# One x load and two stores under way in the column stages, first tables dealt out anew, ScalarE's spreads in parts

## The chip, the cores and the metric

The kernel runs on all 8 cores of one Trainium2 chip. Every core has its own eighth of the columns and talks to no other core. The metric is the device time of the slowest core, in microseconds (us).

## What is computed

`x` has 16 channels (M), 2048 rows (T) and 2048 columns (S), in float32. Two layers follow each other, of the same form:

```python
wI = w + eye(M)
ret = einsum('BGMTS,GMN->BGNTS', x, wI)                                        # base
ret += einsum('BGITS,BTGIM->BGMTS', einsum('BGMTS,BTGIM->BGITS', x, qw1), qw2) # by row
ret += einsum('BGITS,BSGIM->BGMTS', einsum('BGMTS,BSGIM->BGITS', x, kw1), kw2) # by column
ret += x * qdd (by row) + x * kdd (by column)
```

So each row t has a 16x16 matrix (base, rank 2 of qw1 and qw2, diagonal qdd), each column s has one too (kw1, kw2, kdd), and a layer is the sum of both products.

## The kernel before

**Tiles.** A core has 256 columns. A tile is 64 pairs of columns (all 128 columns of a block) by half of the rows, 8 MB of x. There are four: (row set 0, block 0), (0, 1), (1, 1), (1, 0). Of a tile 128 partitions hold 16 channels by 4 lanes by 2 halves. `inner` and `outer` are its two SBUF buffers; `outer` is 88 pairs long, so tile t+1 finds 24 pairs (6 chunks of 4 pairs) free while tile t is there, and needs the place of 10 chunks of tile t.

**Phases.** Each tile goes through `ORDER` = k0, q0, q1, k1: column products of layer 0, row products of layer 0, rows of layer 1, columns of layer 1. A phase is 32 groups of 4 matrices. A group is 8 matmuls of 64x64 by 128 into one of 7 PSUM banks, then an evacuation of 128x512: ScalarE copies k0 and q1 (line 543), VectorE adds q0 and k1 to what is in SBUF (line 514). `rounds` (lines 68 to 73) fixes one order for all engines: 32 rounds of k0 of tile 0; then for each tile a row stage (q0 with q1 three groups behind, 35 rounds) and a column stage (k1 of the tile with k0 of the next one group behind, 33 rounds; 32 rounds of k1 alone for the last tile). TensorE takes the groups in this order and waits ahead of a round for all that the round needs (lines 566 to 575), among it the x chunk of the k0 group; a chunk of 4 pairs (512 KB) serves two groups.

**Weights.** The 16x16 matrices lie in `q_table` and `k_table`. 16 of them, a step, are spread to block form in `ring` (two slots for each of the streams `own` = k0, q0 and `swap` = q1, k1) one step ahead of their use. VectorE spreads all steps of `own` and the even ones of `swap` in one instruction (line 483), ScalarE the odd ones of `swap` in four, one for each lane, in a row (line 530), all at the first group of the step before.

**Tables.** `items` (line 114) deals out the building from factors loaded by DMA. VectorE has 7 items: the first, third and fourth step of `k_table` directly (`first` 0, 2, 3) and four `piece` items, each a column table's sixteenth that is saved to DRAM in `columns` (`save`, line 370) and read back broadcast into `k_table` (`load_columns`, line 375). GpSimd has `first` 1 and the 16 `rows` items of row set 0 in order of use, then the 16 of row set 1. `MAKES` says after which group of k0 VectorE makes its next item. An item's factors are loaded by `load_factors`, which waits until the item 3 (GpSimd) or 4 (VectorE) before it is built. VectorE's factors lie in the end of `outer`, in the place of the last `EARLY_CHUNKS` chunks of tile 1.

**SyncE** issues nearly all DMAs in program order (lines 387 to 458): the x loads of tile 0 with factors, saves and one table load between them; then, in the row stage of each tile, factors for GpSimd, the 6 x loads of the next tile that find room, and the tables of the next phase; in the column stage the loop of lines 451 to 456:

```python
for n, c in enumerate(leaving):                  # 16 chunks
    store(tile, c)                               # waits for k1's group, 2 DMAs of 256 KB
    if n >= 2 and tile < LAST and n - 2 < CHUNKS - free:
        load_x(tile + 1, coming[free + n - 2])   # waits for the store of that place
```

A load waits (line 327) until the store that frees its place has landed: the load after store n needs store n-2.

Of the kernel before, what the change touches and what calls it, by code (L numbers as in the profile page):

```python
# [10 lines left out]
P = 128  # L11
LAYERS = 2
# [29 lines left out]
DIRECT = 4  # L42
MAKES = {4: 3, 12: 4, 16: 5, 20: 6}
EARLY_CHUNKS = 4
# [9 lines left out]
def build(nc, x, base, q_factors, k_factors, out):  # L54
# [56 lines left out]
    def first_matrix(tile, ph, s):  # L111
        return SIDE - STEP * (s + 1) if backwards(tile, ph) else STEP * s

    items = {
        "dve": [("first", 0), ("piece", (0, 0)), ("first", 2), ("first", 3)] + [
            ("piece", (layer, bl)) for layer, bl in ((1, 0), (0, 1), (1, 1))],
        "pool": [("first", 1)] + [("rows", (s, layer, r)) for s in range(LANE_SETS) for r in range(STEPS)
                                  for layer in range(LAYERS)],
    }

    with ExitStack() as ctx:
# [20 lines left out]
        sizes = {"factors": DEPTHS["dve"] * STEP * FACTORS, "diag": STEP * M, "pieces": 2 * STEP * M, "ident": P}  # L142
# [6 lines left out]
        pieces = early_part("pieces").rearrange("p (i r n) -> p i r n", i=2, r=STEP)  # L149
        factors = {"dve": early_part("factors").rearrange("p (i r f) -> p i r f", i=DEPTHS["dve"], r=STEP), "pool": pool_factors}  # L150
        dve_diag = early_part("diag").rearrange("p (r n) -> p r n", r=STEP)
# [43 lines left out]
        def piece_at(i):  # L195

            return sum(kind == "piece" for kind, _ in items["dve"][:i])

        def built_by(b, kind, what):
            return built[b], items[b].index((kind, what)) + 1  # L200
# [34 lines left out]
        def table_wait(eng, tile, ph, s):  # L235
            if ph[0] == "q":
                eng.wait_ge(*built_by("pool", "rows", (TILES[tile][0], LAYER[ph], s)))
            elif (tile, ph) == (0, "k0") and s < DIRECT:
                eng.wait_ge(*built_by("pool" if s == 1 else "dve", "first", s))
            else:  # L240
                part = first_matrix(tile, ph, s) * 2 // SIDE
                direct = (LAYER[ph], part) == (0, 0)
                eng.wait_ge(k_loaded[LAYER[ph]][part], (k_loads(tile) - direct) * 16)
# [22 lines left out]
        def make(eng, b, i):  # L266
# [9 lines left out]
            elif kind == "piece":  # L276
                entries = pieces[:, piece_at(i) % 2, :, :]
# [5 lines left out]
            diag, rest = (entries, second[:, :, 0, :]) if b == "pool" else (dve_diag, entries)  # L283
# [4 lines left out]
            if kind == "piece" and piece_at(i) >= 2:  # L288
                eng.wait_ge(saved[piece_at(i) - 2], 32)
# [43 lines left out]
        def _(sp):  # L333
# [6 lines left out]
            def load_x(tile, c):  # L340
# [6 lines left out]
                if tile == 1 and c >= CHUNKS - EARLY_CHUNKS:  # L347
                    for n in range(LAYERS * BLOCKS):
                        sp.wait_ge(saved[n], 32)
# [17 lines left out]
            def save(n):  # L367
                i = next(i for i, o in enumerate(items["dve"]) if o[0] == "piece" and piece_at(i) == n)
                layer, bl = items["dve"][i][1]
                sp.wait_ge(built["dve"], i + 1)  # L370
                for half in range(HALVES):
                    sp.dma_start(columns[layer, bl, half].rearrange("m (s f) -> (m s) f", s=E),
                                 pieces[:, n % 2, :, :].rearrange("p r n -> p (r n)")).then_inc(saved[n], 16)
# [16 lines left out]
            load_factors(sp, "dve", 2)  # L390
            load_x(0, 1)
            load_factors(sp, "pool", 1)
            for half in range(HALVES):
                sp.dma_start(base_sb[half * HALF:(half + 1) * HALF, :, :],
                             base.rearrange("l (p s) n -> s p l n", s=LANE_SETS)[0]).then_inc(base_loaded, 16)
            load_x(0, 2)
            load_factors(sp, "dve", 3)
            load_x(0, 3)
            save(0)
            load_x(0, 4)  # L400
            load_factors(sp, "pool", 2)
            load_x(0, 5)
            load_factors(sp, "dve", 4)
            load_x(0, 6)
            load_columns(0, "k0", 1, SIDE // 2, SIDE)
            load_x(0, 7)
            load_factors(sp, "pool", 3)
            load_factors(sp, "dve", 5)
            load_x(0, 8)
            load_x(0, 9)  # L410
            load_factors(sp, "pool", 4)
# [234 lines left out]
```

## Time and profile before

| | us |
|---|---|
| median of 3 runs | 433.95 (433.19 to 434.54) |
| profiled execution | 428.93 |
| its span, core 0 (slowest) | 427.1 |
| spans of the 8 cores | 416.7 to 427.1 |
| busy in core 0's span: TensorE, VectorE, ScalarE, GpSimd | 320.8, 290.9, 216.5, 126.0 |

All stages are seen well in VectorE's evacuations on core 0: k0 of tile 0 until 61.3; row stages from 61.3, 160.5, 255.0 and 347.4; column stages from 108.5, 202.4, 299.2 and 388.5 us. Times below are of core 0, from the start of its span. The page is read thus: busy shares say how much an engine works; idle time is listed with what ended it; "issue" is idle time that nothing in the profile explains.

### The profile page before, as it was taken

Reading aid. Unit: us, or ns where it says so; the run is one execution under the profiler, and the core shown is the slowest. Engines: PE = TensorE matmul, PEld = TensorE weight load, DVE = VectorE, ACT = ScalarE, POOL = GpSimd, SP = SyncE. Lnnn points to the kernel's source line nnn. Section 1 sums busy time; section 2 is a strip of 40 time slices with the busy share of each in tenths; the row PEclk is TensorE's granted clock in tenths of the full one; section 3 lists DMA queues with packets and bytes.
Section 4 is the critical chain, followed back from the end, with each engine's and each line's share of the span. In section 5 each row is a group of like instructions: output and inputs, shape, how many; then the busy total and the mean of one; then the engine's idle time right before and its main releaser. Section 6 shows DMA issues by size and latency. Waiting matters only on the chain.

```text
span 427.1 us, 18250 instructions; the slowest of 8 cores (416.7 to 427.1 us)
## 1 busy us (share of the span) xinstructions
PE 320.8 (75%) x8248; PEld 300.8 (70%) x8248; DVE 290.9 (68%) x386; ACT 216.5 (51%) x386; POOL 126.0 (30%) x170
## 2 busy tenths in 40 slices
PE   7575789767975877987946669399956796989990
PEld 7565688656874776977845568398845685879990
DVE  4726449647864749696965469478975775987880
ACT  1233467455744534676843437367844544774420
POOL 2533778994000000999154367000000000000000
PEclk9989999898989869899999999989998998999997
DMA  7999995381599978554799997700699992003998
GB/s 152 251 244 263 293 320 143 121 243 61 128 285 306 308 215 236 147 159 130 188 309 312 300 334 231 228 5 3 156 288 313 301 270 66 4 3 85 250 249 209
DMA packets 84700, 86.58 MB, mean 203 GB/s; under 512 B 12560, under 2 KB 79120, under 8 KB 84624
## 3 DMA queue, kind: packets, MB, share of 16 engines
q1 hardware_dynamic: 83584, 85.14, 70.3%
q8 instruction: 65, 1.06, 1.0%
q10 hardware_dynamic: 1040, 0.29, 0.3%
q14 instruction: 11, 0.09, 0.1%
HBM read 50.81 MB, written 34.60 MB: 200 GB/s over the span
## 4 chain that ended last, share of the span: by engine, by line
PE 41%; DMA 19%; issue 13%; DVE 10%; SPq 7%; POOL 7%; ACT 1%; POOLq 0%; DVEq 0%
PE prod L587 41%; DMA outer<-x_tiles 9%; DMA pool_factors<-q_factors 5%; DVE ring_own L483 3%; SPq L363 3%; DVE inner L514 2%; POOL pool_factors L287 2%; DVE outer L514 2%; DMA out_tiles<-outer 2%; POOL q_table L301 2%; SPq L351 2%; POOL q_table L306 1%; DMA columns<-outer 1%; DMA outer<-k_factors 1%; POOL q_table L294 1%
## 5 line engine op out<-in xcount | busy, mean ns | idle before, releaser
L587 PE MATMUL prod<-outer,ring_own 64*64 64x128 f32 x4096 | 268.9, 284 | 53.8 <-issue 22.5
L587 PE MATMUL prod<-inner,ring_swap 64*64 64x128 f32 x4096 | 264.4, 283 | 40.4 <-DMA outer<-x_tiles 27.6
L587 PEld LDWEIGHTS prod<-outer,ring_own 64*64 64x64 f32 x4096 | 246.0, 139 | 64.6 <-issue 38.3
L587 PEld LDWEIGHTS prod<-inner,ring_swap 64*64 64x64 f32 x4096 | 244.8, 138 | 49.3 <-issue 34.5
L543 ACT ACTIVATE inner<-prod 128x512 f32<-128x512 f32 x128 | 75.4, 599 | 111.5 <-PE prod L587 111.3
L514 DVE TENSOR_TENSOR outer<-prod,outer 128x512 f32<-128x512 f32 x128 | 85.9, 688 | 60.2 <-PE prod L587 59.7
L514 DVE TENSOR_TENSOR inner<-prod,inner 128x512 f32<-128x512 f32 x128 | 83.8, 686 | 29.4 <-PE prod L587 28.5
L543 ACT ACTIVATE outer<-prod 128x512 f32<-128x512 f32 x128 | 73.6, 601 | 59.1 <-PE prod L587 58.9
L287 POOL TENSOR_TENSOR pool_factors<-pool_factors 128x512 f32<-128x512 f32 x33 | 35.1, 1063 | 133.2 <-DMA pool_factors<-q_factors 123.6
L483 DVE TENSOR_TENSOR ring_own<-k_table,mask 128x1024 f32<-128x1024 f32 x32 | 38.8, 1212 | 13.3 <-DMA k_table<-columns 7.4
L483 DVE TENSOR_TENSOR ring_own<-q_table,mask 128x1024 f32<-128x1024 f32 x32 | 38.8, 1212 | 9.7 <-POOL q_table L306 7.9
L530 ACT ACTIVATE ring_swap<-k_table,same_e 128x256 f32<-128x256 f32 x64 | 36.5, 726 | 14.5 <-PE prod L587 14.5
L530 ACT ACTIVATE ring_swap<-q_table,same_e 128x256 f32<-128x256 f32 x64 | 37.5, 754 | 8.6 <-POOL q_table L306 4.3
L297 POOL TENSOR_TENSOR pool_factors<-pool_factors 128x256 f32<-128x256 f32 x33 | 25.6, 776 | 0.0
L301 POOL TENSOR_TENSOR q_table<-q_table,base_sb 128x256 f32<-128x256 f32 x32 | 24.1, 754 | 0.0
L306 POOL TENSOR_TENSOR q_table<-pool_factors,q_table 128x256 f32<-128x256 f32 x32 | 22.3, 697 | 4.6
L294 POOL TENSOR_TENSOR q_table<-same_m,pool_factors 128x256 f32<-128x256 f32 x32 | 21.1, 659 | 0.0
L483 DVE TENSOR_TENSOR ring_swap<-q_table,mask 128x1024 f32<-128x1024 f32 x16 | 19.4, 1212 | 1.1 <-POOL q_table L306 1.0
L483 DVE TENSOR_TENSOR ring_swap<-k_table,mask 128x1024 f32<-128x1024 f32 x16 | 19.4, 1211 | 0.0
L287 DVE TENSOR_TENSOR outer<-outer 128x512 f32<-128x512 f32 x7 | 5.1, 724 | 7.7 <-DMA outer<-k_factors 7.7
L562 PE MATMUL prod<-outer 128*128 128x128 f32 x56 | 7.9, 312 | 1.5 <-POOL outer L464 1.5
L562 PEld LDWEIGHTS prod<-outer 128*128 128x128 f32 x56 | 7.7, 227 | 1.5 <-POOL outer L464 1.5
(22 smaller groups left out, 18.5 us busy)
## 6 DMA issues: line engine op xcount, KB each, us to landing
outer<-x_tiles SPq DMA_DIRECT2D x64, 512.0 KB, 7.8
out_tiles<-outer SPq DMA_DIRECT2D x128, 256.0 KB, 5.8
pool_factors<-q_factors SPq DMA_DIRECT2D x32, 280.0 KB, 6.9
k_table<-columns SPq DMA_DIRECT2D x11, 512.0 KB, 9.1
columns<-outer SPq DMA_DIRECT2D x8, 128.0 KB, 6.3
outer<-k_factors SPq DMA_DIRECT2D x6, 140.0 KB, 6.6
outer<-k_factors SPq DMA_DIRECT2D x3, 280.0 KB, 9.5
outer<-k_factors ACTq DMA_DIRECT2D x1, 280.0 KB, 4.9
```

Source lines behind the costliest of these rows:

```text
L287: eng.tensor_tensor(second, second, first, ALU.mult).then_inc(multiplied_out[b], 1)
L294: eng.tensor_tensor(diag, same[:, :].rearrange("p (o n) -> p o n", o=1).broadcast_to([P, STEP, M]), of_diag, ALU.mult).then_inc(multiplied ...
L297: eng.tensor_tensor(rest, second[:, :, 0, :], second[:, :, 1, :], ALU.add).then_inc(summed[b], 1)
L301: eng.tensor_tensor(diag, diag, base_sb[:, layer, :].rearrange("p (o n) -> p o n", o=1).broadcast_to([P, STEP, M]), ALU.add).then_inc(summ ...
L306: eng.tensor_tensor(entries, rest, diag, ALU.add).then_inc(built[b], 1)
L363: sp.dma_start(there[h * HALF:(h + 1) * HALF], outer[half * HALF:(half + 1) * HALF, first:first + CHUNK_PAIRS, :, :].rearrange("p a t w -> ...
L483: dve.tensor_tensor(*spread_all(stream, at, mask)).then_inc(filled[stream]["dve"], 1)
L514: dve.tensor_tensor(there, products(*group), there, ALU.add).then_inc(dve_evac, 1)
L530: last = act.activation(ring[stream][:, at % RINGS, :, :, e], table_of(*streams[stream][at]), ACT.Copy, scale=same_e[:, e:e + 1])
L543: act.activation(tile_of(*group), products(*group), ACT.Copy).then_inc(act_evac, 1)
L562: pe.matmul(prod[:, j % BANKS, 0, :], ident, ident, start=True, stop=True)
L587: last = pe.matmul(prod[there * HALF:(there + 1) * HALF, bank(*group), j, :], ring[stream][rows, at % RINGS, one - first_matrix(tile, ph, ...
```

## The change

- `STORE_LEAD` = 2: in the column loop of every tile but the last, store n waits until store n-2 has landed.
- `LOAD_LAG` = 3: the first x load of the loop comes after store 3 and not after store 2, and each further one waits until the x load before it has landed.
- `DIRECT` = 2: VectorE makes only `first` 0, then `piece` (0, 0), then four `rows` items (steps 0 and 3 of both layers). GpSimd makes `first` 1, the other twelve `rows` items of row set 0, then the three other pieces, then row set 1. Steps 2 and 3 of k0's table are now read back from `columns`, as steps 4 to 7 were.
- Pieces are built in `k_table`'s layer 1 half (`piece_place`). The three saves of GpSimd's pieces and the table load for k1 of tile 0 move from k0 of tile 0 to the end of its row stage, behind the x loads; the table load waits for all four saves. The order of factor loads among the x loads of tile 0 is new. `EARLY_CHUNKS` is 3.
- ScalarE's four spread instructions of a step come as 1, 2 and 1, after the first, second and third group of the step before (`SHARES`).

```diff
-DIRECT = 4
-MAKES = {4: 3, 12: 4, 16: 5, 20: 6}
-EARLY_CHUNKS = 4
+DIRECT = 2
+LOAD_LAG = 3
+STORE_LEAD = 2
+SHARES = {0: ((0,),), 1: ((1, 2),), 2: ((3,),)}
+MAKES = {4: 2, 8: 3, 12: 4, 16: 5}
+EARLY_CHUNKS = 3
...
+    pieces = [(0, 0), (1, 0), (0, 1), (1, 1)]
+    by_vector = (0, 3)
     items = {
-        "dve": [("first", 0), ("piece", (0, 0)), ("first", 2), ("first", 3)] + [
-            ("piece", (layer, bl)) for layer, bl in ((1, 0), (0, 1), (1, 1))],
-        "pool": [("first", 1)] + [("rows", (s, layer, r)) for s in range(LANE_SETS) for r in range(STEPS)
-                                  for layer in range(LAYERS)],
+        "dve": [("first", 0), ("piece", (0, 0))] + [
+            ("rows", (0, layer, r)) for r in by_vector for layer in range(LAYERS)],
+        "pool": [("first", 1)] + [
+            ("rows", (0, layer, r)) for r in range(STEPS) if r not in by_vector for layer in range(LAYERS)] + [
+            ("piece", piece) for piece in pieces[1:]] + [
+            ("rows", (s, layer, r)) for s in range(1, LANE_SETS) for r in range(STEPS) for layer in range(LAYERS)],
     }
...
             def load_columns(tile, ph, part, lo, hi):
                 layer, bl = LAYER[ph], TILES[tile][1]
-                sp.wait_ge(saved[piece_at(items["dve"].index(("piece", (layer, bl))))], 32)
+                sp.wait_ge(saved[pieces.index((layer, bl))], 32)
+                if (tile, ph) == (0, "k1"):
+                    for n in range(len(pieces)):
+                        sp.wait_ge(saved[n], 32)
...
             load_x(0, 5)
+            load_columns(0, "k0", 0, DIRECT * STEP, SIDE // 2)
+            load_columns(0, "k0", 1, SIDE // 2, SIDE)
...
             for tile in range(len(TILES)):
-                if new_table(tile):
-                    if tile:
-                        wait_phase_spread(sp, tile - 1, "k1")
+                if tile and new_table(tile):
+                    wait_phase_spread(sp, tile - 1, "k1")
                     load_table(tile, "k1")
...
                     for n in range(sent, free):
                         load_x(tile + 1, coming[n])
+                    if tile == 0:
+                        for n in range(1, len(pieces)):
+                            save(n)
+                        load_table(tile, "k1")
                     if new_table(tile + 1):
                         wait_phase_spread(sp, tile, "k0")
                         load_table(tile + 1, "k0")
...
                 for n, c in enumerate(leaving):
+                    if tile < LAST and n >= STORE_LEAD:
+                        sp.wait_ge(stored[leaving[n - STORE_LEAD]], (tile + 1) * 32)
                     store(tile, c)
-                    if n >= 2 and tile < LAST and n - 2 < CHUNKS - free:
-                        load_x(tile + 1, coming[free + n - 2])
+                    if n >= LOAD_LAG and tile < LAST and n - LOAD_LAG < CHUNKS - free:
+                        if n > LOAD_LAG:
+                            sp.wait_ge(x_loaded[(tile + 1) % 2][coming[free + n - LOAD_LAG - 1]], (tile + 1) // 2 * 16 + 16)
+                        load_x(tile + 1, coming[free + n - LOAD_LAG])
...
-                for group in some:
-                    for stream, at in next_spreads(*group):
-                        spread(stream, at)
-                    if group == (0, "k0", GROUPS - 1):
+                for tile, ph, n in some:
+                    for stream, at in next_spreads(tile, ph, n - n % STEP_GROUPS):
+                        for lanes in SHARES.get(n % STEP_GROUPS, ()):
+                            spread(stream, at, lanes)
+                    if (tile, ph, n) == (0, "k0", GROUPS - 1):
                         spread("swap", 1)
```

## Rows read from the trace of the kernel before

**Rows 1.** Windows by stage: busy us (count) per engine, granted clock, DMA share, GB/s
```profile
0.00:61.00 61.00, 41.65 (x585) 39.19 (x587) 29.87 (x44) 20.67 (x35) 29.47 (x42) 0.97 0.98 253
61.00:108.00 47.00, 36.57 (x1027) 34.16 (x1025) 33.83 (x44) 26.71 (x48) 36.20 (x49) 0.93 0.49 147
108.00:160.00 52.00, 39.20 (x1029) 36.50 (x1027) 33.83 (x44) 26.30 (x49) 0.00 (x0) 0.87 0.87 255
160.00:202.00 42.00, 35.68 (x1033) 33.37 (x1032) 33.91 (x44) 26.74 (x50) 28.70 (x38) 0.96 0.59 171
202.00:254.00 52.00, 33.89 (x1017) 30.90 (x1015) 34.29 (x44) 26.46 (x48) 21.69 (x30) 0.97 0.95 281
...
299.00:347.00 48.00, 34.47 (x1024) 31.73 (x1018) 34.29 (x44) 26.72 (x48) 0.00 (x0) 0.96 0.92 273
```

**Rows 2.** Waits, 299 to 347 us: total us, times, longest
```profile
PE prod L587 <- DMA outer<-x_tiles: 11.8, 8, 2.8
```

**Rows 3.** Chain of work, 316 to 345 us: start, us, what
```profile
328.70 7.86 DMA out_tiles<-outer
...
336.58 7.64 DMA outer<-x_tiles
```

**Rows 4.** Chain of work, 110 to 165 us
```profile
128.70 1.74 issue
...
131.65 2.30 ACT ring_swap L530 x4
```

**Rows 5.** SyncE's issues in the three loaded column stages: start, us issuing
```profile
118.62 1.18 SPq L351 DMA_DIRECT2D outer<-x_tiles  x1
...
212.81 0.97 SPq L351 DMA_DIRECT2D outer<-x_tiles  x1
...
307.47 0.61 SPq L351 DMA_DIRECT2D outer<-x_tiles  x1
...
309.89 1.13 SPq L351 DMA_DIRECT2D outer<-x_tiles  x1
...
336.58 0.68 SPq L351 DMA_DIRECT2D outer<-x_tiles  x1
```

**Rows 6.** VectorE's first evacuation of row stages 1, 2 and 3
```profile
160.51 0.69 DVE L514 TENSOR_TENSOR inner<-prod,inner 128x512 f32<-128x512 f32 x1 [1.36 <-PE prod L587]
...
255.02 0.69 DVE L514 TENSOR_TENSOR inner<-prod,inner 128x512 f32<-128x512 f32 x1 [1.21 <-PE prod L587]
...
347.39 0.69 DVE L514 TENSOR_TENSOR inner<-prod,inner 128x512 f32<-128x512 f32 x1 [1.18 <-PE prod L587]
```

**Rows 7.** DMA issues, median us to landing: 77:79, 191:192, 307:308, 309:340, 110:111
```profile
outer<-x_tiles SPq DMA_DIRECT2D x1, 512.0 KB, 3.7
...
outer<-x_tiles SPq DMA_DIRECT2D x1, 512.0 KB, 5.1
...
outer<-x_tiles SPq DMA_DIRECT2D x1, 512.0 KB, 5.8
...
outer<-x_tiles SPq DMA_DIRECT2D x9, 512.0 KB, 7.6
...
out_tiles<-outer SPq DMA_DIRECT2D x1, 256.0 KB, 3.2
```

**Rows 8.** Waits, 61 to 108 us
```profile
DVE ring_own L483 <- POOL q_table L306: 7.9, 3, 3.4
```

**Rows 9.** Chain: GpSimd's items 9 and 10 begin; VectorE's timeline: spread for k0, tile 1
```profile
68.98 1.07 POOL pool_factors L287
...
73.06 1.08 POOL pool_factors L287
...
101.12 1.21 DVE L483 TENSOR_TENSOR ring_own<-k_table,mask 128x1024 f32<-128x1024 f32 x1
```

**Rows 10.** GpSimd's groups, 62 to 101 us: busy us, mean ns
```profile
L301 POOL TENSOR_TENSOR q_table<-q_table,base_sb 128x256 f32<-128x256 f32 x10 | 7.3, 735 | 0.0
```

**Rows 11.** DMA issues, 90.6 to 91 us: median us to landing
```profile
k_table<-columns SPq DMA_DIRECT2D x1, 512.0 KB, 8.0
```

More of the change, by code:

```diff
@@ L193, in wait_phase_spread, with built_by, piece_place @@
                 eng.wait_ge(*filled_by(stream, at))
-        def piece_at(i):
-            return sum(kind == "piece" for kind, _ in items["dve"][:i])
-        def built_by(b, kind, what):
+        def built_by(kind, what):
+            b = next(b for b in items if (kind, what) in items[b])
             return built[b], items[b].index((kind, what)) + 1
+        def piece_place(piece):
+            first = pieces.index(piece) * STEP
+            return k_table[:, 1, first:first + STEP, :]
         def base_of(tile):
@@ L236, in table_wait @@
             if ph[0] == "q":
-                eng.wait_ge(*built_by("pool", "rows", (TILES[tile][0], LAYER[ph], s)))
+                eng.wait_ge(*built_by("rows", (TILES[tile][0], LAYER[ph], s)))
             elif (tile, ph) == (0, "k0") and s < DIRECT:
-                eng.wait_ge(*built_by("pool" if s == 1 else "dve", "first", s))
+                eng.wait_ge(*built_by("first", s))
             else:
                 part = first_matrix(tile, ph, s) * 2 // SIDE
-                direct = (LAYER[ph], part) == (0, 0)
-                eng.wait_ge(k_loaded[LAYER[ph]][part], (k_loads(tile) - direct) * 16)
+                eng.wait_ge(k_loaded[LAYER[ph]][part], k_loads(tile) * 16)
         def table_of(tile, ph, s):
@@ L276, in make @@
             elif kind == "piece":
-                entries = pieces[:, piece_at(i) % 2, :, :]
+                entries = piece_place(what)
             else:
@@ L280, in make @@
                 entries = q_table[:, layer, r * STEP:(r + 1) * STEP, :]
-            diag, rest = (entries, second[:, :, 0, :]) if b == "pool" else (dve_diag, entries)
+            diag, rest = entries, second[:, :, 0, :]
             eng.wait_ge(*factors_there(b, i))
@@ L347, in load_x @@
                 if tile == 1 and c >= CHUNKS - EARLY_CHUNKS:
-                    for n in range(LAYERS * BLOCKS):
-                        sp.wait_ge(saved[n], 32)
+                    sp.wait_ge(built["dve"], len(items["dve"]))
                 first = base_of(tile) + c * CHUNK_PAIRS
@@ L367, in save @@
             def save(n):
-                i = next(i for i, o in enumerate(items["dve"]) if o[0] == "piece" and piece_at(i) == n)
-                layer, bl = items["dve"][i][1]
-                sp.wait_ge(built["dve"], i + 1)
+                layer, bl = pieces[n]
+                sp.wait_ge(*built_by("piece", pieces[n]))
                 for half in range(HALVES):
                     sp.dma_start(columns[layer, bl, half].rearrange("m (s f) -> (m s) f", s=E),
-                                 pieces[:, n % 2, :, :].rearrange("p r n -> p (r n)")).then_inc(saved[n], 16)
+                                 piece_place(pieces[n]).rearrange("p r n -> p (r n)")).then_inc(saved[n], 16)
             def load_columns(tile, ph, part, lo, hi):
                 layer, bl = LAYER[ph], TILES[tile][1]
-                sp.wait_ge(saved[piece_at(items["dve"].index(("piece", (layer, bl))))], 32)
+                sp.wait_ge(saved[pieces.index((layer, bl))], 32)
+                if (tile, ph) == (0, "k1"):
+                    for n in range(len(pieces)):
+                        sp.wait_ge(saved[n], 32)
                 some = columns[layer, bl].rearrange("h m (r o) -> (h m) r o", o=M)[:, lo:hi]
@@ L521, in _, with spread @@
                         spread("swap", 0)
-                        spread("swap", 1)
         @block.scalar
         def _(act):
-            def spread(stream, at):
+            def spread(stream, at, lanes=range(LANES)):
                 if spreader(stream, at) == "act":
-                    ready_to_spread(act, stream, at)
-                    for e in range(LANES):
+                    if lanes[0] == 0:
+                        ready_to_spread(act, stream, at)
+                    for e in lanes:
                         last = act.activation(ring[stream][:, at % RINGS, :, :, e], table_of(*streams[stream][at]),
                                               ACT.Copy, scale=same_e[:, e:e + 1])
-                    last.then_inc(filled[stream]["act"], 1)
+                    if lanes[-1] == LANES - 1:
+                        last.then_inc(filled[stream]["act"], 1)
             load_factors(act, "dve", 1)
```

41 lines of the change are left out of this document (17 added, 24 removed).

## The prediction

> **What bounds the kernel now.** I read the windows by stage first [rows 1]. Every stage but the first does the same work on VectorE, 33.8 to 34.3 us, and that is the largest load of one engine apart from TensorE's 34 to 39. The reader is to set the length of each stage against it: the row stage of tile 1 takes 42 us, but k0 of tile 0 takes 61, the row stage of tile 0 47, and the three loaded column stages 52, 52 and 48. In these column stages the DMA share is 0.87, 0.95 and 0.92, in the row stages half of that. So some 10 us in each column stage stand beside full DMA engines.
>
> Then the waits of such a stage [rows 2]: TensorE waits 11.8 us for x. And the chain [rows 3], where the loop shows itself: a store takes 7.9 us to land, the x load that needs its place is issued 0.02 us later and takes 7.6 us. This is a ring of six free chunk places (TensorE, evacuation, store, load, and round again), in which both DMA legs are long because the engines are full. In the column stage of tile 0 the chain shows another wait ahead of x: "issue", 1.7 us in the row that stands here, five such pieces of 1.6 to 3.2 us in the stage, and pieces of ScalarE's spread of 2.3 us, of which there are two [rows 4]. In the row stage of tile 0 VectorE waits 7.9 us for GpSimd's tables [rows 8].
>
> **The column loop, the largest term.** Before, the x loads of tile 3 are issued from 307.47 to 336.58 us, ten of them, one each 3.23 us [rows 5], and each takes a median of 7.6 us to land (the fourth of [rows 7]); so two or more are always under way, and the time of one is hidden behind the next. After, each waits for the one before: the pace is the landing time L of one load itself, plus the restart, which is 0.02 to 0.05 us [rows 3], 0.5 us for nine. What was latency beside other work goes on the path that sets the end, since TensorE already waits for x there.
>
> The first load of the loop moves behind store 3, which is the slot of the second load before: 118.6, 212.8 and 309.9 us in the three stages [rows 5]. From the slot ten landings follow, 10L + 0.5, and then the last two rounds and the hand-over to the row stage: in tile 2 the last load is issued at 336.58, lands 7.6 later at 344.2, and the row stage begins at 347.4 [rows 5 to 7], that is 3.2 us. So the next row stage begins at slot + 10L + 3.7, against 160.5, 255.0 and 347.4 before [rows 6].
>
> The trace has no load under these conditions (alone of its kind, with at most two stores beside it, every core busy in the same way). The nearest rows [rows 7]: 3.7 us with almost nothing beside it; 5.1 us with a factor load just ahead and one x load behind; 5.8 us for the first load of a column stage, with stores ahead and behind and a second load after it. The steady state after the change has a store issued right behind each load, and the store ahead mostly landed, since a half store alone takes 3.2 us. I take 4.4, the middle of the first two rows, and keep 3.7 and 5.8 as ends.
>
> - L = 4.4: 118.6 + 47.7 = 166.3 (+5.8), 212.8 + 47.7 = 260.5 (+5.5), 309.9 + 47.7 = 357.6 (+10.2): together +21.5 us.
> - L = 3.7: 40.7 instead of 47.7, so 7.0 less each: +0.5 us in all.
> - L = 5.1: +42.5 us. L = 5.8: +63.5 us.
>
> Tile 2's stage loses most, as it was the quickest. The stages of tile 0 and 1 carry 3 and 5 factor loads of 280 KB instead of none and 8; they go behind a load and ahead of the store, in time when the DMA engines would be idle: nothing, with 1 us either way. The "issue" pieces of tile 0 are in its 160.5 already; they can go, because TensorE then has more time per chunk, but x would be what is late. The limit on stores costs nothing: a store that waits for its second predecessor has two periods of over 4 us, more than the 5.8 us of a transfer in company. Behind SyncE's new waits are queued stores and GpSimd's factors; the stores free places three loads ahead, so they aren't late.
>
> The Trainium skill ("DMA: Bandwidth & Descriptors", section "Anatomy of one DMA — SWDGE (gpsimd) path") puts a DMA at a fixed 2.0 us plus its bytes at 436 GB/s, and under "Latency and other measured facts" says that the fixed part shrinks with lighter HBM load. An estimate from it is 3.2 us for 512 KB; the sum by it would be 5 us less in each stage than at 3.7, some -14 us in all, a gain. The row for a load nearly alone is 3.7, so the trace doesn't bear it out so far.
>
> **Tile 0: tables.** GpSimd's item takes 4.1 us [rows 9] and paces the row stage. Four row items go to VectorE, which has idle time in k0 of tile 0 (29.9 us busy of 61 [rows 1]), so the row tables are some 16 us earlier and the 7.9 us of waits go. What is late next: the column tables. Three pieces follow GpSimd's twelve row items, each 4.1 - 0.7 = 3.4 us, as they lack the addition of the base [rows 10]. In the profile before GpSimd's eighth item after `first` ends at 69.0; the new order has its factor loads one place earlier in SyncE's list and no table loads ahead of them, worth 5 us or so, and this is item 8 of 15: 69 - 5 + 4 x 4.1 + 3 x 3.4 = 90.6 us at the end of the last piece. Then two half saves (1.3 us issuing, 3.2 landing [rows 7]), 95; then four table loads in a row, of which VectorE's spread at group 28 of q0 needs the third. One takes 8.0 us behind two x loads [rows 11]; the third of four I put at 7 us: 102. Before, this spread ran at 101.1 [rows 9]. So the gain of the row tables is given back at the column tables, and the k0 stage's own saving (its factor loads come in longer pieces; 0 to -3 us) is swallowed by the same wait. What follows the spread is a little shorter, as no row table is late any more: I take -1 us, with -8 (the 5 us by which this row stage exceeds tile 1's, and 3 of k0) and +5 as ends. Step 2 of k0 now waits for a save and a load, perhaps until 28 us instead of 24; x is what k0 lives on until 57 us, and TensorE catches up: 0, at most +2.
>
> **ScalarE's spreads.** The same number of instructions, four to a step, only dealt over three groups. ScalarE has 26 to 27 us of work per stage [rows 1]. The two 2.3 us pieces in the chain of tile 0's columns halve [rows 4], but x is late there after the change: 0, between -2 and +2 (the last lane comes one round before the step's use).
>
> **Sum.** +21.5 - 1 = +20.5 us on the profiled execution: 428.9 + 20.5 = 449.4. Its time is 5.0 us below the median of the runs shown; on the median that is 433.95 + 20.5 = 454.5 us.
>
> **Rivals.**
> - *Loads land as if alone, and the tables come in time (faster).* The full queue is what makes a load take 7.6 us; with a short one it takes 3.7, and the pace of the loop stays near the old one: +0.5. If then the column tables land before 92 us, the row stage of tile 0 shrinks to tile 1's length, -8. For it: DMA shares of 0.9 leave no idle time to lose, and "issue" may be short as well. Against: the pace before is 3.2 us, below any landing time in the trace, and the tables' sum above. Time: 433.95 - 7.5 = 426.5. It decides from L under 3.9. By the skill's figure of above it would be about 412. Chance 0.12.
> - *The two cancel:* L near 3.8 and -1 to -3 from the tables: 434, within 0.3%. Chance 0.05.
> - *Stores share the engines with the one load, as in the first load of a stage:* L = 5.8 and +63.5: 496 us; at L = 5.1, 475. For it: all eight cores do the same at that time. Against: there a second load was under way. Chance 0.15 for over 472.
> - *The change doesn't do what it says,* as x loads in the loop were already held by stores: not so, since 7.6 us of landing at one issue each 3.2 us is more than two under way.
>
> **How the numbers follow.** My forecast (L of 3.9 to 5.0, slower) has 0.68: 439 to 472 us. Faster by over 0.3% 0.12, within 0.3% (about what a measurement of this kernel can tell from no change) 0.05, slower 0.83. The range reaches from 437 to 472 and leaves out most of the faster case and the slow end.
>
> **What would show it.** Right: in columns x loads are issued one each 4.4 us and land after 4.3 to 4.5; the DMA share there falls to 0.75 or so; TensorE's waits for x grow to 17 us or more per stage; the row stages of tiles 1 and 2 keep their lengths; GpSimd's tables vanish from VectorE's waits in tile 0, and `k_table` from `columns` comes in for them. Wrong: column stages of 48 us or less, landings under 3.7 us, or a row stage of tile 0 under 42 us.

## The result and the profile after

The changed kernel takes 466.12 us (median of 5 runs, 461.55 to 467.98) against 433.19 us for the kernel before; the ratio is 1.0853, with a 95% interval of 1.0766 to 1.094. That is some 37 us more by the ratio. Ratios here compare runs in the faster of the two states that executions of this kernel fall into, with runs of the kernel before made beside them (its medians were 429.5 to 431.2 us in the experiments), while times are medians of all runs, so a ratio is not the quotient of two times shown. I had forecast 20.5 us more and a range of 437 to 472 us: the sign is right, the size too small by nearly half.

First the windows by stage of the changed kernel, on core 4, the slowest (columns as in [rows 1]; the stages end later, so the windows are its own):

```profile
0.00:59.00 59.00, 44.97 (x595) 43.64 (x597) 33.10 (x45) 21.23 (x36) 35.36 (x49) 0.91 0.94 253
59.00:107.00 48.00, 36.82 (x1032) 34.05 (x1031) 33.44 (x45) 27.84 (x49) 25.61 (x34) 0.93 0.50 147
107.00:172.00 65.00, 42.35 (x1026) 38.56 (x1020) 34.54 (x45) 27.16 (x47) 4.05 (x6) 0.79 0.74 217
172.00:214.00 42.00, 33.64 (x1022) 31.03 (x1022) 33.97 (x44) 27.55 (x49) 36.22 (x49) 1.00 0.56 171
214.00:279.00 65.00, 41.15 (x1037) 37.39 (x1033) 34.62 (x45) 28.05 (x48) 20.07 (x27) 0.82 0.78 226
...
323.00:386.00 63.00, 39.91 (x1020) 36.44 (x1013) 34.36 (x44) 27.49 (x48) 0.00 (x0) 0.84 0.73 212
```

VectorE's work per stage is the same, the row stages of tile 0 and 1 are 48 and 42 us (47 and 42 before), and the three loaded column stages have gone from 52, 52 and 48 us to 65, 65 and 63. The DMA share in them has fallen from 0.87, 0.95 and 0.92 to 0.74, 0.78 and 0.73. The engines are less full and the stage is longer: the loads are held back ahead of the engines. The granted clock there is lower too (0.79 to 0.84 against 0.87 to 0.97), and TensorE has longer pauses; what the clock itself adds isn't separated here.

Why, the chain of work says, in the column stage of tile 2, 340 to 366 us (start, us, what), where before it went over stores and loads in turn [rows 3]:

```profile
334.15 6.58 DMA outer<-x_tiles
340.73 0.02 issue
340.75 5.47 DMA outer<-x_tiles
346.22 0.02 issue
346.24 3.95 DMA outer<-x_tiles
350.19 0.02 issue
350.20 3.68 DMA outer<-x_tiles
353.89 0.02 issue
353.90 5.77 DMA outer<-x_tiles
```

Landing, 0.02 us, landing: one load behind the other without a gap. The SyncE timeline of the same stage has the first and the last of the ten issues (start, us issuing), answering to [rows 5]:

```profile
334.15 0.75 SPq L354 DMA_DIRECT2D outer<-x_tiles  x1
...
376.05 0.37 SPq L354 DMA_DIRECT2D outer<-x_tiles  x1
```

(376.05 - 334.15) / 9 = 4.66 us a load, where it was 3.23. The waits of the stage, answering to [rows 2], and then the DMA issues with their median landing from 334 to 335 us and from 340 to 377 us, answering to [rows 7]:

```profile
PE prod L600 <- DMA outer<-x_tiles: 18.5, 9, 3.7
```

```profile
outer<-x_tiles SPq DMA_DIRECT2D x1, 512.0 KB, 6.6
...
outer<-x_tiles SPq DMA_DIRECT2D x9, 512.0 KB, 4.0
```

A load lands in 4.0 us instead of 7.6, which looks good in a table by line, and this stage is 15 us longer, since nothing is hidden behind it any more.

Tile 0. The timeline of VectorE at the end of the row stage, answering to [rows 9], has the wait that I had set in place of GpSimd's:

```profile
99.50 1.22 DVE L495 TENSOR_TENSOR ring_own<-k_table,mask 128x1024 f32<-128x1024 f32 x1 [3.86 <-DMA k_table<-columns]
```

The spread that ran at 101.1 us runs at 99.5, and the column stage begins at 107.0 instead of 108.5.

To compare all runs I take the stages' lengths from VectorE's and ScalarE's first evacuations, as medians of the 8 cores (us; of cores 0 to 3 for e12, whose other cores ran longer; "pace" is the time from one x load to the next in the column loops of tiles 0, 1 and 2, the last column the time from a column stage's start to its first x load):

```
                        k0  row0  col0  row1  col1  row2  col2  row3  col3   pace             first load
before                49.3  47.5  50.6  41.9  53.0  43.1  49.0  39.2  28.7   3.36 3.59 3.24    7.5  7.7  8.3
after                 45.9  47.5  63.2  41.9  64.2  44.1  60.4  40.4  28.7   4.79 5.00 4.54   11.1 11.2 11.1
no load wait (e1)     46.5  48.8  56.9  41.7  55.5  44.4  53.7  40.6  28.7   3.90 3.76 3.58   11.1 11.1 11.1
only load wait (e2)   49.5  47.4  61.4  41.7  65.4  42.7  60.0  38.1  28.7   4.97 5.53 4.72    7.5  7.9  8.2
two loads (e3)        45.8  47.9  55.2  41.8  55.6  44.3  52.3  40.4  28.7   3.74 3.80 3.49   11.1 11.1 11.1
old columns (e4)      45.8  48.4  53.0  41.5  53.7  43.2  50.0  40.7  28.7   3.50 3.56 3.20    8.7  8.7  9.0
only tables (e5)      45.5  49.5  52.9  40.7  52.1  41.4  48.9  38.5  28.7   3.61 3.62 3.23    8.1  7.9  8.3
only spreads (e6)     49.0  48.4  51.1  42.0  52.9  45.5  50.9  40.5  28.7   3.31 3.56 3.24    8.7  8.7  9.3
only store limit (e7) 49.0  47.4  50.3  41.7  53.2  43.0  48.4  37.9  28.7   3.47 3.70 3.32    8.1  8.2  8.3
only later slot (e8)  48.6  47.9  52.2  43.4  56.6  42.3  51.9  38.1  28.7   3.50 3.84 3.50    9.9 10.1  9.9
tables, limit (e9)    46.3  47.8  51.2  42.9  51.8  42.9  49.1  37.6  28.7   3.59 3.70 3.39    8.7  7.8  8.3
spreads in two (e10)  48.6  48.5  49.6  42.2  53.1  43.5  50.2  38.6  28.7   3.32 3.51 3.23    7.6  8.4  8.5
k0 table first (e11)  46.0  45.4  52.2  42.8  52.6  41.4  48.9  37.3  28.7   3.65 3.67 3.33    8.7  8.1  8.2
only two loads (e12)  49.4  47.5  49.9  40.8  51.6  42.8  47.9  38.6  28.7   3.45 3.66 3.34    7.5  7.7  8.3
```

From before to after, the three loaded column stages (col0 to col2) grow by 35.2 us in sum (152.6 to 187.8), and all other stages shrink by 1.2 (249.7 to 248.5). By stage, the loss is in the column stages.

### The profile page after: what moved, and what is told of

It is laid out like the page before. It is cut to its first block, busy times and chain, and to the rows that moved or that the text cites. A ratio compares the mean times of both kernels' runs of the same rounds, so it can differ in the third digit from the quotient of the medians.

```text
span 463.5 us, 18300 instructions; the slowest of 8 cores (451.8 to 463.5 us)
## 1 busy us (share of the span) xinstructions
PE 337.1 (73%) x8248; PEld 313.7 (68%) x8248; DVE 294.8 (64%) x386; ACT 224.1 (48%) x386; POOL 121.3 (26%) x162
## 4 chain that ended last, share of the span: by engine, by line
DMA 40%; PE 28%; issue 8%; POOL 8%; DVE 7%; ACT 6%; SPq 2%; POOLq 0%; DVEq 0%
DMA outer<-x_tiles 31%; PE prod L600 28%; DMA pool_factors<-q_factors 5%; ACT ring_swap L541 3%; POOL pool_factors L293 3%; DVE ring_own L495 2%; DVE inner L525 2%; DMA columns<-k_table 2%; DMA k_table<-columns 2%; ACT outer L555 2%; DVE outer L525 1%; POOL q_table L305 1%; DMA outer<-k_factors 1%; POOL q_table L310 1%; POOL q_table L298 1%
## 5 line engine op out<-in xcount | busy, mean ns | idle before, releaser
L600 PE MATMUL prod<-inner,ring_swap 64*64 64x128 f32 x4096 | 277.0, 290 | 77.2 <-DMA outer<-x_tiles 58.3
L600 PEld LDWEIGHTS prod<-inner,ring_swap 64*64 64x64 f32 x4096 | 252.7, 142 | 89.6 <-issue 59.5
L600 PE MATMUL prod<-outer,ring_own 64*64 64x128 f32 x4096 | 282.2, 292 | 39.3 <-issue 12.1
L600 PEld LDWEIGHTS prod<-outer,ring_own 64*64 64x64 f32 x4096 | 256.6, 144 | 50.1 <-issue 18.0
L555 ACT ACTIVATE outer<-prod 128x512 f32<-128x512 f32 x128 | 77.5, 606 | 65.1 <-PE prod L600 65.0
L541 ACT ACTIVATE ring_swap<-k_table,same_e 128x256 f32<-128x256 f32 x64 | 42.0, 735 | 14.5 <-PE prod L600 14.5
L541 ACT ACTIVATE ring_swap<-q_table,same_e 128x256 f32<-128x256 f32 x64 | 44.5, 758 | 0.0
L298 POOL TENSOR_TENSOR q_table<-same_m,pool_factors 128x256 f32<-128x256 f32 x28 | 19.1, 681 | 51.4 <-DVE ring_own L495 51.4
L305 POOL TENSOR_TENSOR q_table<-q_table,base_sb 128x256 f32<-128x256 f32 x28 | 21.2, 756 | 0.2 <-DVE base_sb L514 0.2
L310 POOL TENSOR_TENSOR q_table<-pool_factors,q_table 128x256 f32<-128x256 f32 x28 | 19.6, 699 | 4.0
```

The lines of the kernel that those rows point to most:

```text
L298: eng.tensor_tensor(diag, same[:, :].rearrange("p (o n) -> p o n", o=1).broadcast_to([P, STEP, M]), of_diag, ALU.mult).then_inc(multiplied ...
L305: eng.tensor_tensor(diag, diag, base_sb[:, layer, :].rearrange("p (o n) -> p o n", o=1).broadcast_to([P, STEP, M]), ALU.add).then_inc(summ ...
L310: eng.tensor_tensor(entries, rest, diag, ALU.add).then_inc(built[b], 1)
L541: last = act.activation(ring[stream][:, at % RINGS, :, :, e], table_of(*streams[stream][at]), ACT.Copy, scale=same_e[:, e:e + 1])
L555: act.activation(tile_of(*group), products(*group), ACT.Copy).then_inc(act_evac, 1)
L600: last = pe.matmul(prod[there * HALF:(there + 1) * HALF, bank(*group), j, :], ring[stream][rows, at % RINGS, one - first_matrix(tile, ph, ...
```

## The experiments

My theory (A): one x load at a time sets the pace. Its rivals: the limit on stores, the later first load, the spreads or the tables.

### The wait between loads

e1, the changed kernel without it:

```diff
-                        if n > LOAD_LAG:
-                            sp.wait_ge(x_loaded[(tile + 1) % 2][coming[free + n - LOAD_LAG - 1]], (tile + 1) // 2 * 16 + 16)
```

> The changed kernel with one thing undone: an x load in the column loop no longer waits for the x load before it. First load still behind store 3, stores still at most two under way, tables and spreads as changed. Theory A (one load at a time sets the pace, about 5 us each in the changed kernel's trace, ten per stage): the three loaded column stages go from 63 to 65 us back to 48 to 53, time 430 to 437 us. Rival B (the limit on stores, or the later first load, cost as much or more): stays above 450 us.

Measured: 444.0 us, ratio to before 1.0323 (1.0249 to 1.0396). The column stages fall from 187.8 to 166.1 us in sum, and not to the 152.6 of before. The wait is the largest part: taking it out gives back 5.3 of the 8.5 points. But 3% remains that A alone doesn't explain; neither number of the expectation was met.

e2, the kernel before with it, and nothing else:

```diff
                     if n >= 2 and tile < LAST and n - 2 < CHUNKS - free:
+                        if n > 2:
+                            sp.wait_ge(x_loaded[(tile + 1) % 2][coming[free + n - 3]], (tile + 1) // 2 * 16 + 16)
                         load_x(tile + 1, coming[free + n - 2])
```

> The kernel before with one thing added: in the column loop an x load waits until the x load before it has landed. Loads still begin behind store 2, stores are not limited further, tables and spreads as before. Theory A: this alone makes most of the loss, column stages of 60 to 64 us, each a little shorter than in the changed kernel as the first load goes 2.4 us earlier: 458 to 466 us. Rival B (the loss needs the limit on stores or the new tables too): under 445 us.

Measured: 460.29 us, ratio 1.07 (1.0652 to 1.0748), column stages of 61.4, 65.4 and 60.0 us. This wait alone, in the kernel before, costs 7.0%. On every core the next load is issued 0.02 us (median) after the last one has landed. The SyncE timeline, core 7, tile 2, has the issues 3.97 and 4.99 us apart:

```profile
342.80 0.37 SPq L351 DMA_DIRECT2D outer<-x_tiles  x1
343.22 1.24 SPq L363 DMA_DIRECT2D out_tiles<-outer  x2
346.77 0.37 SPq L351 DMA_DIRECT2D outer<-x_tiles  x1
347.19 1.24 SPq L363 DMA_DIRECT2D out_tiles<-outer  x2
351.76 0.37 SPq L351 DMA_DIRECT2D outer<-x_tiles  x1
```

e3 and e12 change the dose: two loads under way, in the changed kernel and in the kernel before.

```diff
-                        if n > LOAD_LAG:
-                            sp.wait_ge(x_loaded[(tile + 1) % 2][coming[free + n - LOAD_LAG - 1]], (tile + 1) // 2 * 16 + 16)
+                        if n > LOAD_LAG + 1:
+                            sp.wait_ge(x_loaded[(tile + 1) % 2][coming[free + n - LOAD_LAG - 2]], (tile + 1) // 2 * 16 + 16)
```

> The changed kernel with two x loads under way instead of one: a load waits for the last but one. Theory A: with two under way the pace is half a landing time; landings of 6 to 7 us give 3.0 to 3.5 us each, that is the pace of the kernel before, 430 to 438 us. A rival reading of A, in which landing times grow in proportion to what is under way (engines full): landing near 10 us, no gain over the changed kernel, above 455 us.

Measured: 442.71 us, ratio 1.0329 (1.0276 to 1.0382), above the 430 to 438 that I expected and the same as without any wait (e1), pace 3.74, 3.80 and 3.49 us with landings of 6.7 to 7.1.

```diff
                     if n >= 2 and tile < LAST and n - 2 < CHUNKS - free:
+                        if n > 3:
+                            sp.wait_ge(x_loaded[(tile + 1) % 2][coming[free + n - 4]], (tile + 1) // 2 * 16 + 16)
                         load_x(tile + 1, coming[free + n - 2])
```

> The kernel before with only a limit of two x loads under way in the column loop. Theory A by its dose: one load alone costs its whole landing time per chunk (4.6 us), two cost half of it; landings of 7 us give 3.5 us a chunk, that is the old pace: 0.99 to 1.01 of before. Rival: any wait between loads costs a good part of the 7%: over 1.02.

Measured: 428.31 us, ratio 0.9937 (0.9891 to 0.9983). One load under way costs 7%, two under way cost nothing. So it is the step from two to one that costs, as the pace of one is a whole landing.

### What else is in the 3%

e4, the changed kernel with the column loop of before:

```diff
-LOAD_LAG = 3
+LOAD_LAG = 2
...
-                    if tile < LAST and n >= STORE_LEAD:
-                        sp.wait_ge(stored[leaving[n - STORE_LEAD]], (tile + 1) * 32)
...
-                        if n > LOAD_LAG:
-                            sp.wait_ge(x_loaded[(tile + 1) % 2][coming[free + n - LOAD_LAG - 1]], (tile + 1) // 2 * 16 + 16)
```

> The changed kernel with the column loop of the kernel before (no wait for the last load, no wait for the last but one store, first load behind store 2); tables and spreads as changed. Theory: the tables and spreads give almost nothing, column stage of tile 0 begins at 106 to 108 us: 430 to 434 us, within 1% of the kernel before. Rival: they are worth 5 us or more, hidden in the changed kernel by the column stages: under 428 us, or they cost, over 438 us.

Measured: 435.33 us, ratio 1.0126 (1.008 to 1.0173): slower than before, a little outside what I expected of it. The k0 stage is 3.5 us shorter, and the stages behind it are longer, the last row stage by 1.5. Tables and spreads together cost 1.3%, in spite of the shorter k0 stage. The next four runs do one part each, on the kernel before.

e5, only the tables: `items`, `DIRECT`, `MAKES`, `EARLY_CHUNKS`, `piece_place`, SyncE's order in tile 0 and the moved saves as in the change.

```diff
-SHARES = {0: ((0,),), 1: ((1, 2),), 2: ((3,),)}
+SHARES = {0: ((0, 1, 2, 3),)}
```

(and the column loop as in e4)

> The kernel before with only the tables dealt out anew (items, saves, order of loads in tile 0); column loop and ScalarE's spreads as before. In the run with tables and spreads new, the stages were k0 45.8 (49.3 before), row 0 48.4 (47.5), column stages 53.0, 53.7, 50.0 (50.6, 53.0, 49.0), last row stage 40.7 (39.2), medians of the cores. Theory C (the tables give back in row stage 0 what k0 gains, and the spreads cost about 1 us in each later stage): this one is 426 to 430 us, 0 to 1% faster than before. Rival D (the tables cost, by the factor loads they move into column stage 0): over 432 us, the column stage of tile 0 at 53 us as there.

Measured: 427.53 us, ratio 0.996 (0.9914 to 1.0005). The gain of 3.8 us in k0 is there (45.5 against 49.3), and 2.0 are given back in the row stage of tile 0 and 2.3 in the column stage after it. The waits of the row stage, core 4, 60 to 110 us, name the new one:

```profile
DVE ring_own L491 <- DMA k_table<-columns: 7.0, 1, 7.0
```

e6, only the spreads:

```diff
+SHARES = {0: ((0,),), 1: ((1, 2),), 2: ((3,),)}
...
-                    for e in range(LANES):
+                    for e in lanes:
...
-                for group in some:
-                    for stream, at in next_spreads(*group):
-                        spread(stream, at)
+                for tile, ph, n in some:
+                    for stream, at in next_spreads(tile, ph, n - n % STEP_GROUPS):
+                        for lanes in SHARES.get(n % STEP_GROUPS, ()):
+                            spread(stream, at, lanes)
```

> The kernel before with only ScalarE's four spread instructions dealt out over three groups. Theory C: the last lane comes after the third group, so TensorE waits for it or for ScalarE's late evacuation at the start of odd steps, 1 us or so in each of seven stages: 1 to 2% slower, 434 to 438 us, row stages 40 to 41 us in tile 3 instead of 39. Rival D: no difference, within 0.5% of before.

Measured: 439.43 us, ratio 1.0189 (1.0126 to 1.0252). A part that I had costed at nothing makes 1.9%. The waits of TensorE for ScalarE's `outer` and `ring_swap` over the span from 10 us on, first of the kernel before (core 0), then of e6 (core 5):

```profile
PEld prod L587 <- ACT outer L543: 2.2, 4, 1.4
...
PEld prod L587 <- ACT ring_swap L530: 0.8, 2, 0.4
```

```profile
PEld prod L591 <- ACT outer L546: 18.6, 17, 2.6
...
PE prod L591 <- ACT outer L546: 13.9, 10, 2.4
...
PEld prod L591 <- ACT ring_swap L532: 10.3, 10, 1.5
...
PE prod L591 <- ACT ring_swap L532: 7.7, 8, 1.2
```

And ScalarE's timeline at the begin of a step in the last row stage, first of the kernel before, then of e6 (start, us from the first's start to the last's end, count):

```profile
363.32 2.36 ACT L530 ACTIVATE ring_swap<-q_table,same_e 128x256 f32<-128x256 f32 x4
365.44 2.16 ACT L543 ACTIVATE outer<-prod 128x512 f32<-128x512 f32 x4
```

```profile
362.44 0.77 ACT L532 ACTIVATE ring_swap<-q_table,same_e 128x256 f32<-128x256 f32 x1
363.07 0.60 ACT L546 ACTIVATE outer<-prod 128x512 f32<-128x512 f32 x1
363.56 1.29 ACT L532 ACTIVATE ring_swap<-q_table,same_e 128x256 f32<-128x256 f32 x2
364.65 0.63 ACT L546 ACTIVATE outer<-prod 128x512 f32<-128x512 f32 x1
365.18 0.74 ACT L532 ACTIVATE ring_swap<-q_table,same_e 128x256 f32<-128x256 f32 x1
```

Four spreads in a row take 2.36 us, as they overlap each other. In e6 the last lane has two more evacuations ahead of it and ends at 365.92, 3.48 us after the first began. The chain of e6 has TensorE's next work right behind it:

```profile
364.85 0.43 ACT outer L546
365.29 0.73 issue
366.01 3.15 PE prod L591 x95
```

The chain names the evacuation that ended at 365.28 us, 0.73 us before TensorE goes on. The last lane ended at 365.92, 0.09 us before it, and the program lets TensorE into the next step only then. So part of what the profile puts down to `outer` is the spread's. Counted over all steps (medians of the cores): TensorE starts within 0.16 us of the end of the last lane, after a pause, in 4 of ScalarE's 32 steps in the kernel before and in 22 to 23 of them in e6, and the pauses ahead of these starts add up to 2.7 and 24.2 us.

e10 asks which of the two it is, any split or the late end (the rest of the edit as in e6):

```diff
+SHARES = {0: ((0, 1),), 1: ((2, 3),)}
```

> The kernel before with ScalarE's four spread instructions in two parts of two, after the first and second group, so that the last lane comes one group earlier than in the change and two pairs still run back to back. Theory H (what costs is the late end of the spread and the lost overlap of neighbours): under 1.01 of before, TensorE's waits for ring_swap under 8 us in sum, against 18 in the run with three parts. Rival I (any split costs the same, since an evacuation between spreads is what delays): 1.015 to 1.02 as with three parts.

Measured: 433.15 us, ratio 1.0014 (0.9966 to 1.0062). Split in two, with the end one group earlier, the spreads cost nothing. The waits of TensorE, core 2:

```profile
PEld prod L591 <- ACT ring_swap L532: 1.9, 5, 0.9
...
PE prod L591 <- ACT ring_swap L532: 0.7, 1, 0.7
...
PEld prod L591 <- ACT outer L546: 0.4, 1, 0.4
```

So a split as such isn't the fault. From the start of the first lane to the end of the last it is 2.3 us in the kernel before, 2.9 in e10 and 3.8 in e6 (medians of the steps, then of the cores), and TensorE starts right behind the last lane in 12 to 13 of 32 steps of e10, after pauses of 8.2 us in sum. This points to the late end. e10 has one part less and the earlier end at the same time; a run with all four lanes after the third group, which would separate them, wasn't made.

e7, only the limit on stores:

```diff
                 for n, c in enumerate(leaving):
+                    if tile < LAST and n >= 2:
+                        sp.wait_ge(stored[leaving[n - 2]], (tile + 1) * 32)
                     store(tile, c)
```

> The kernel before with only the limit on stores in the column loop: store n waits until store n-2 has landed. My forecast put this at nothing. In the run that had the limit and the later first load but no wait between loads, loads were issued each 3.75 us, against 3.4 before. Theory E (a store then blocks the loads behind it in SyncE's program, so the limit slows the loads too): 1 to 2.5% slower, 434 to 440 us, x loads issued each 3.6 us or more. Rival F (the later first load makes all of that): within 0.5% of before.

Measured: 428.67 us, ratio 0.9927 (0.9886 to 0.9967). Theory E, that the limit slows the loads and costs time, is gone: the pace of the loads is 3.47, 3.70 and 3.32 us, hardly slower than before, and their median landing falls by 0.6 to 1.1 us (7.35, 7.47 and 6.95 us against 8.16, 8.55 and 7.56, medians of the cores).

e8, only the later slot:

```diff
-                    if n >= 2 and tile < LAST and n - 2 < CHUNKS - free:
-                        load_x(tile + 1, coming[free + n - 2])
+                    if n >= 3 and tile < LAST and n - 3 < CHUNKS - free:
+                        load_x(tile + 1, coming[free + n - 3])
```

> The kernel before with only the later slot of the x loads: the first one of the loop behind store 3 and not store 2, and so on. Theory: all ten loads come one slot of 2.4 to 3.4 us later, and TensorE waits for x: two to three us in each of three stages, up to 9 us in all, 434 to 438 us. Rival F: it makes all of the rest, also a slower pace of the loads (3.7 us each): over 438 us. Rival G: the engines are full anyway, so a later start is caught up by quicker landings: within 0.5% of before.

Measured: 438.35 us, ratio 1.0155 (1.0103 to 1.0207), just above the 434 to 438 that I expected, the column stages 1.6, 3.6 and 2.9 us longer. A later start isn't caught up; the first load comes 1.6 to 2.4 us later, and the pace is 0.1 to 0.3 us a load slower as well.

The five parts alone add up to 7.0 + 1.55 + 1.89 - 0.73 - 0.4 = 9.3%, against 8.5% (7.7 to 9.4) for all together. Without the wait between loads the other four add up to 2.3%, and e1, which has them together, measured 3.2% (2.5 to 4.0). How the parts act on each other is not separated by these runs.

### Better than both?

e9, tables and the limit on stores, neither of which cost anything alone:

```diff
-LOAD_LAG = 3
+LOAD_LAG = 2
...
-SHARES = {0: ((0,),), 1: ((1, 2),), 2: ((3,),)}
+SHARES = {0: ((0, 1, 2, 3),)}
...
-                        if n > LOAD_LAG:
-                            sp.wait_ge(x_loaded[(tile + 1) % 2][coming[free + n - LOAD_LAG - 1]], (tile + 1) // 2 * 16 + 16)
```

> The two parts of the change that cost nothing by the runs so far, together: tables dealt out anew (ratio 0.996 alone) and the limit on stores (0.993 alone), with the loads of the column loop and ScalarE's spreads as before. If they add up: 0.985 to 0.995 of before, 425 to 429 us. Rival: the limit on stores gains only by chance of the chip, 0.995 to 1.003.

Measured: 429.88 us, ratio 0.9945 (0.9899 to 0.9992). No better than the limit alone.

e11, the same as e9, and besides, the table that VectorE waits for comes first:

```diff
-    pieces = [(0, 0), (1, 0), (0, 1), (1, 1)]
+    pieces = [(0, 0), (0, 1), (1, 0), (1, 1)]
...
-                        for n in range(1, len(pieces)):
-                            save(n)
-                        load_table(tile, "k1")
-                    if new_table(tile + 1):
+                        save(1)
+                        save(2)
+                        wait_phase_spread(sp, tile, "k0")
+                        load_table(tile + 1, "k0")
+                        save(3)
+                        load_table(tile, "k1")
+                    elif new_table(tile + 1):
```

> As the run with tables and the limit on stores, but at the end of row stage 0 the table that VectorE waits for first (k0 of tile 1) is built, saved and loaded first, ahead of k1's table of tile 0. Theory (the gain of the row tables is given back at the column tables): the wait of VectorE for k_table in row stage 0, 7 us in the slowest core of the run with the tables alone, shrinks by 3 us or more and the time with it: 0.980 to 0.990 of before. Rival: k1's table becomes late in its place, no difference to the run beside it.

Measured: 427.38 us, ratio 0.9978 (0.9922 to 1.0033), not the 0.980 to 0.990 that I expected. The wait itself is gone; row from the waits of core 4, 60 to 110 us:

```profile
DVE ring_own L496 <- DMA k_table<-columns: 0.4, 1, 0.4
```

The row stage of tile 0 is 45.4 us instead of 47.8, the column stage after it 52.2 instead of 51.2. In the profiled execution something of it arrives, but its timed runs don't tell it from e9 or from the kernel before. Whether it gains anything stays open. The versions whose interval lies below 1 are e7, e9 and e12, by 0.73, 0.55 and 0.63%. Three small differences among so many comparisons are weak evidence, and e11, which has the limit on stores too, doesn't repeat them. No version here is shown to be better than the kernel before.

## Why the prediction was right in sign and too small

- **What bounds the kernel** held: the full DMA engines and TensorE's wait for x in the column stages. All of the loss is there.
- **The loads' pace becomes L plus a restart** held to the digit: 0.02 us between a landing and the next issue, one load after another through the stage. The step of the prediction that failed in size is the term L: I took 4.4 us as the middle of 3.7 and 5.1. Measured in the changed kernel, core 4: (168.7 - 118.1) / 10 = 5.1, (275.7 - 225.7) / 10 = 5.0 and (381.7 - 334.2) / 10 = 4.75 us, from the first issue to the last landing. The median row of 4.0 us would have misled here too: the sum goes by the mean, and in it are a first load of 6.6 us and three others of 5.5 to 5.8. With L as measured, 0.7 + 0.6 + 0.35 us more on ten loads, the sum of +21.5 becomes +38, and the three stages of the two traces differ by 12.9, 11.9 and 15.2, that is 40 us. These are the slowest cores of the two executions; over all cores the medians are 4.8, 4.9 and 4.5 us, which gives +32, against 35.2 measured. The row of 5.8 us, the first load of a column stage, was the end on which I gave too little weight, and the row of 5.1 was close to the value.
- **The slot** was right in size. The later slot alone costs 1.55%, 6.7 us, and I had moved the first loads by 2.4 to 2.8 us in each of three stages. The first load of the changed kernel came at 11.1 us into a stage, where I read 10.1 to 10.7: half a microsecond to one more. In e6, with the spreads alone, it comes at 8.7 instead of 7.5 us in tile 0, so part may be theirs.
- **The limit on stores costs nothing** was right, by e7.
- **Tables**: -1 us forecast, -0.4% (-3.7 to +0.2 us) measured, and by the mechanism that I gave: k0 gains, and the spread of tile 1's k0 at group 28 waits for the third of four table loads, at 99.5 us where I had put 102. The last piece was done at 86.8 us and not at 90.6, and the third load landed 9.2 us after the first was issued and not 7. What I missed is that k0 gains 3.4 us (3.8 in e5) and not 0 to 3, and that the column stage of tile 0 is 2.3 us longer in e5. Three factor loads for GpSimd have moved into it; that they are the cause isn't tested, and in e9, which has them too, it is only 0.6 us longer.
- **ScalarE's spreads** was the step that failed outright: "0, between -2 and +2". Alone they cost 1.9%, 8 us. I had costed ScalarE by its busy time of 26 us per stage, which leaves room. I had seen that the last lane comes one round before its use, and put no price on it. Nor does the late x hide it: of the growth in e6, 4.7 us are in the four row stages, where no x is waited for, and 2.3 in the three column stages; and in the changed kernel TensorE starts right behind the last lane in 19 to 20 of 32 steps, after pauses of 20.6 us in sum, not far from e6's 24.2. I had expected the row stage of tile 2 to keep its length; it is 1.0 us longer, and that of tile 3 1.2.
- **The rival by the Trainium skill's figure** is refuted by the trace. The Trainium skill ("DMA: Bandwidth & Descriptors", "Anatomy of one DMA — SWDGE (gpsimd) path") gives a fixed 2.0 us plus the bytes at 436 GB/s, an estimate of 3.2 us for 512 KB. That section is on DMAs that GpSimd issues; SyncE issues these. The quickest load of the loop on core 4 landed in 3.58 us, and the mean was 5 us, in company of stores. The Trainium skill's note on the same page ("Latency and other measured facts") that the fixed part shrinks with lighter HBM load agrees in direction only: 7.6 us became 4.0 in the median, a fall larger than the whole fixed part of 2.0.
- **A reading** was too wide: VectorE's 33.8 to 34.3 us hold for five of the stages only; the row stages of tiles 2 and 3 have 33.6 and 32.6 us and the last column stage 24.7. No term of the sum uses it.

## What to carry to other kernels

A transfer's landing time is a cost only where it is serial: before a limit on transfers under way is put in, divide the landing time under that limit by the number allowed, and compare with the pace that the consumer has now. Here, in the kernel before, one load under way gave 5.1 us per chunk against 3.4, and two gave 3.5 and cost nothing. And when one engine's block of small instructions is dealt out among others, cost it by when the last of them is done, not by busy time.

## What the runs showed of the hardware that I had not expected

Four ScalarE instructions of 128x256 in a row take 2.36 us, one alone 0.74 to 0.77; ScalarE's busy time on the 128 spreads goes from 74.0 to 86.8 us by the split alone (kernel before, then e6, the groups by line):

```profile
L530 ACT ACTIVATE ring_swap<-q_table,same_e 128x256 f32<-128x256 f32 x64 | 37.5, 754 | 8.6 <-POOL q_table L306 4.3 <-PE prod L587 4.3
L530 ACT ACTIVATE ring_swap<-k_table,same_e 128x256 f32<-128x256 f32 x64 | 36.5, 726 | 14.5 <-PE prod L587 14.5
```

```profile
L532 ACT ACTIVATE ring_swap<-q_table,same_e 128x256 f32<-128x256 f32 x64 | 44.6, 760 | 3.2 <-POOL q_table L307 3.2
L532 ACT ACTIVATE ring_swap<-k_table,same_e 128x256 f32<-128x256 f32 x64 | 42.2, 736 | 14.5 <-PE prod L591 14.5
```

The mean of one is nearly the same in both; what changes is how much neighbours overlap. A spread that follows a spread starts 0.21 us before that one ends, a spread that follows an evacuation 0.10 us (medians of both traces).

A limit of two transfers of a kind beside DMA shares of 0.9, on stores (e7) or on loads (e12), cost no time.

One more thing stands in the traces. Of TensorE's pauses of over 1.2 us that the profile calls "issue", from 10 us on and on all cores of the kernel before, 82 of 86 end 1.7 to 2.7 us (median 2.4) after the start of a 16 KB transfer on the queue that the profile calls "instruction"; in the changed kernel all 30 end 2.2 to 3.0 us after one. A core has 65 such transfers in all. So such a pause seems to be a wait for that transfer; no run here changes it on purpose.
